# Starting two score tiles with four 32-row products of the maxima, projecting values ahead of the output product, and splitting the head of an attention and feed-forward kernel

### Which function is being tuned?

```python
# x: (4, 1024, 128), 16 heads of 64; w_q, w_k, w_v: (128, 1024); w_proj: (1024, 128)
q, k, v = (split_heads(x @ w) for w in (w_q, w_k, w_v))
attn = softmax(einsum('bnqd,bnkd->bnqk', q, k) * 64 ** -0.5)
o = einsum('bnqk,bnkd->bnqd', attn, v)              # heads joined again: (4, 1024, 1024)
y = layernorm(o @ w_proj + b_proj + x, 1e-6) * ln_gamma + ln_beta
x = layernorm(x + y, 1e-5)
h = silu(x @ dequant(w_gate).T) * (x @ dequant(w_up).T)   # hidden size 384
out = layernorm(x + h @ dequant(w_down).T, 1e-5)
```

### Which lines change?

The maxima of the first 512 queries are also put on rows 32 and 96 of a new tile `m_side`, by two more DMAs for each pair. Steps 0 and 1 of a pair now begin, rather than end, with the subtraction of the maxima: `begin_scores` issues four products of 32 rows each, two for each step, into four banks. It waits for the slots of both steps, thus for Q's low part and for the copy of V. Inside a pair, `project_values` now comes ahead of `project_o`, the first tile of the maxima ahead of `begin_scores`, and the second one behind step 1. In the head the first turn of x, its split, the first projections and the copies of q and k go by halves, and the first eight tiles of maxima are ordered by the half of the keys. In the last group the down product of the hidden blocks waits a little less.

```diff
+MAX_ROWS = ((slice(0, 32), slice(64, 96)), (slice(32, 64), slice(96, 128)))
+        m_side = [sb(f"m_side{s}", [128, GROUP], F16) for s in range(2)]
...
+                    if c == 0:
+                        sp.dma_start(m_side[n % 2][64 * h + 32:64 * h + 33, :].rearrange("a (t n) -> a t n", n=128),
+                                     max_rows[0][KT // 2 * h:KT // 2 * (h + 1), :]).then_inc(m_here[n % 2], 16)
...
-            split_x(0)
+            for c in range(2):
+                half = slice(c * GROUP, (c + 1) * GROUP)
+                act.wait_ge((x0_turned, x_turned)[c], 1)
+                act.activation(x_split[:, 0, 0, half], x_ps[0][:, half], ACT.Copy).then_inc(x0_high, 1)
...
             def score(p, step, absent):
...
-                ring_free(p, f"S{step}", absent)
+                if step >= 2:
+                    ring_free(p, f"S{step}", absent)
...
+                begun = step < 2
                 for t, (k, q) in enumerate(((k_hi, q_hi), (k_lo, q_hi), (k_hi, q_lo))):
                     for h in range(2):
-                        pe.matmul(dst[:, h * 512:(h + 1) * 512], k[s][ROWS[h], keys], q[s][ROWS[h], queries],
-                                  start=t == 0, stop=False)
-                if kt == 0:
-                    pe.wait_ge(m_here[s], p.second(64, 32 * (c + 1)))
+                        mm = pe.matmul(dst[:, h * 512:(h + 1) * 512], k[s][ROWS[h], keys], q[s][ROWS[h], queries],
+                                       start=t == 0 and not begun, stop=begun and t == 2)
+                if begun:
+                    mm.then_inc(scores, 1)
+                    return
+                if step == KT:
+                    pe.wait_ge(m_here[s], p.second(96, 96))
...
+            def begin_scores(p, absent):
+
+                s = p.parity
+                ring_free(p, "S0", absent)
+                ring_free(p, "S1", absent)
+                pe.wait_ge(m_here[s], p.second(96, 64))
+                for step, m in ((0, m_tile), (1, m_side)):
+                    dst = ring_of(f"S{step}")
+                    for h in range(2):
+                        rows = MAX_ROWS[step][h]
+                        pe.matmul(dst[:, h * 512:(h + 1) * 512], ones[rows, :], m[s][rows, 0:GROUP],
+                                  start=True, stop=False)
...
-            first_project(0, head_q, q_proj)
-            first_project(1, head_k, k_proj)
+            first_project(0, head_q, 0, head_half)
+            first_project(1, head_k, 0, head_half)
+            first_project(1, head_k, 1, k_proj)
...
             def pair(p, behind, last):
...
+                if not last and behind:
+                    ring_free(p, "V", absent)
+                    project_values(w_n, x_n, ring_of("V"))
                 if behind == 2:
                     pe.wait_ge(o_kept, p.times(2))
                     pe.wait_ge(m_rows, p.times(2, 1))
                     project_o(r, late)
-                if not last and behind:
-                    ring_free(p, "V", absent)
-                    project_values(w_n, x_n, ring_of("V"))
+                max_tiles(p, HALF)
+                begin_scores(p, absent)
                 for step in range(STEPS):
-                    if step < KT:
+                    if 2 <= step < KT:
                         max_tiles(p, HALF + step)
-                    elif not last:
+                    elif step >= KT and not last:
                         max_tiles(n, step - KT)
                     score(p, step, absent)
+                    if step == 1:
+                        max_tiles(p, HALF + 1)
...
-                    pe.wait_ge(h_ready, g * HB + max(j, 1) + 1)
+                    pe.wait_ge(h_ready, g * HB + j + 1)
```

More of the change, by code:

```diff
@@ L169, in attention_ffn_program @@
         w_scaled = sem("w_scaled")
+        x0_turned = sem("x0_turned")
+        x0_high = sem("x0_high")
+        x0_low = sem("x0_low")
+        head_half = sem("head_half")
+        head_kept = sem("head_kept")
         x_based = sem("x_based")
@@ L405, in place_max @@
                 if n < 2:
-                    sp.wait_ge(padded, 3)
+                    sp.wait_ge(padded, 5)
                 else:
@@ L572, in keep_max_rows @@
                     before = n.number - 1
-                    act.wait_ge(m_here[before % 2], before // 2 * 64 + 32 * (c + 1))
+                    act.wait_ge(m_here[before % 2], before // 2 * 96 + 64 + 32 * c)
                 act.activation(max_rows[c][:, :], turned_ps[c][0:KT, 0:128], ACT.Copy).then_inc(m_rows, 1)
@@ L614, in _ @@
             act.activation(w_split[:, 0, 0:4:2, :], w0_stage[:, 0:2, :], ACT.Copy, scale=W_SCALE).then_inc(w0_high, 1)
-            split_x(0)
+            for c in range(2):
+                half = slice(c * GROUP, (c + 1) * GROUP)
+                act.wait_ge((x0_turned, x_turned)[c], 1)
+                act.activation(x_split[:, 0, 0, half], x_ps[0][:, half], ACT.Copy).then_inc(x0_high, 1)
             act.wait_ge(w0v_loaded, 16)
             act.activation(w_split[:, 0, 4, :], w0_stage[:, 2, :], ACT.Copy, scale=W_SCALE).then_inc(w0_high, 1)
-            keep_q(start, head_q)
-            keep_k(start, head_k, True)
+            low, high = slice(0, GROUP), slice(GROUP, 2 * GROUP)
+            act.wait_ge(head_half, 1)
+            act.activation(q_hi[0][:, low], head_q[:, low], ACT.Copy, scale=Q_SCALE).then_inc(head_kept, 1)
+            act.wait_ge(head_half, 2)
+            act.activation(k_hi[0][:, low], head_k[:, low], ACT.Copy, scale=1 / W_SCALE).then_inc(head_kept, 1)
+            act.wait_ge(k_proj, 1)
+            act.activation(k_hi[0][:, high], head_k[:, high], ACT.Copy, scale=1 / W_SCALE).then_inc(k_high, 1)
+            act.wait_ge(q_proj, 1)
+            act.activation(q_hi[0][:, high], head_q[:, high], ACT.Copy, scale=Q_SCALE).then_inc(q_high, 1)
             for at, k in enumerate((1, 0, 2)):
@@ L784, in ring_free, with max_tiles @@
                     pe.wait_ge(exped, p.times(STEPS, int(before[1:]) + 1))
-            def max_tiles(n, m, first=False):
+            def max_tiles(n, m):
                 qt, half = m // 2, m % 2
-                if m == 0 and not first:
+                if m == 0:
                     pe.wait_ge(q_high, n.times(1, 1))
@@ L794, in max_tiles @@
                     if 2 <= n.number <= B:
-                        pe.wait_ge(x_low, n.number)
-                if m == 1 and not first:
+                        pe.wait_ge(x_low, n.number - 1)
+                if m == 1:
                     pe.wait_ge(o_kept, n.times(2, -1))
@@ L880, in _, with first_project @@
             start = Pair(pe, 0, 0)
-            turn_x(0)
+            pe.wait_ge(x_loaded[0], 16)
+            for t in range(KT):
+                mm = pe.transpose(x_ps[0][:, t * 128:(t + 1) * 128], x_tok[:, t * D:(t + 1) * D], ident[:, :])
+                if t == KT // 2 - 1:
+                    mm.then_inc(x0_turned, 1)
+            mm.then_inc(x_turned, 1)
             w0, x0 = w_split[:, 0, :, :], x_split[:, 0, :, :]
-            def first_project(k, dst, done):
+            def first_project(k, dst, c, done):
+                half = slice(c * 512, (c + 1) * 512)
@@ L887, in first_project @@
                 for t, (wp, xp) in enumerate(((2 * k, 0), (2 * k + 1, 0), (2 * k, 1))):
-                    pe.wait_ge((w0_high, w0_low, x_low)[t], 1)
                     if t == 0:
[L890 to L893, removed]
-                mm.then_inc(done, 1)
-            first_project(0, head_q, q_proj)
@@ L897, in _ @@
-            first_project(1, head_k, k_proj)
-            pe.wait_ge(q_high, 1)
-            pe.wait_ge(k_high, 1)
+                        pe.wait_ge(w0_high, 1)
+                        pe.wait_ge(x0_high, c + 1)
+                    if t == 1:
+                        pe.wait_ge(w0_low, 1)
+                    if t == 2 or k == 1:
+                        pe.wait_ge(x0_low, c + 1)
+                    mm = pe.matmul(dst[:, half], w0[:, wp, :], x0[:, xp, half], start=t == 0, stop=t == 2)
+                mm.then_inc(done, 1)
@@ new lines, in first_couple @@
+            def first_couple(m):
+                qt, half = m % (HALF // 2), m // (HALF // 2)
+                if m >= 2:
+                    pe.wait_ge(row_max, m - 1)
+                for h in range(2):
+                    mm = pe.matmul(couple_of(m)[:, h * 512:(h + 1) * 512], q_hi[0][ROWS[h], qt * 128:(qt + 1) * 128],
+                                   k_hi[0][ROWS[h], half * 512:(half + 1) * 512], start=True, stop=True)
+                mm.then_inc(max_scores, 1)
+            first_project(0, head_q, 0, head_half)
@@ L900, in _ @@
+            first_project(1, head_k, 0, head_half)
+            first_project(1, head_k, 1, k_proj)
             w1 = w_split[:, 1, :, :]
             for m in range(HALF):
-                max_tiles(start, m, True)
+                if m == 0:
+                    pe.wait_ge(head_kept, 2)
+                if m == HALF // 2:
+                    pe.wait_ge(k_high, 1)
```

(31 more changed lines are left out.)

### What does the profiler show before the change?

The page is one execution under the profiler, slowest core; times in us unless marked ns, Lnnn a source line. Parts: engine busy times, 40 slices in busy tenths (PEclk is TensorE's granted clock), DMA queues, the critical chain, the costliest instruction groups (busy, mean ns, idle before and its releaser), DMA issues.

```text
span 1318.3 us, 24092 instructions
## 1 busy us (share of the span) xinstructions
PE 1290.1 (98%) x9561; PEld 567.8 (43%) x9561; DVE 1051.6 (80%) x1066; ACT 824.3 (63%) x978; POOL 1180.7 (90%) x542
## 2 busy tenths in 40 slices
PE   5999999999999999999999999999999999999997
PEld 2434444434444443444444444444443444444365
DVE  5677788887788888877787798878778888888865
ACT  4575665566556656675665766566556765666654
POOL 5888889999999999999999999999999999999732
PEclk8999999999999999999999999999999999999999
DMA  4000000000000000000000000000000000000011
GB/s 141 4 18 3 19 20 20 20 20 17 4 20 20 20 20 20 18 4 19 20 19 20 20 20 8 13 19 19 20 20 19 18 4 19 20 19 20 19 42 41
DMA packets 40448, 27.84 MB, mean 21 GB/s; under 512 B 21904, under 2 KB 35856, under 8 KB 40336
## 3 DMA queue, kind: packets, MB, share of 16 engines
q1 hardware_dynamic: 40048, 26.17, 7.7%
q10 hardware_dynamic: 288, 0.13, 0.0%
HBM read 23.53 MB, written 2.36 MB: 20 GB/s over the span
## 4 chain that ended last, share of the span: by engine, by line
PE 87%; POOL 4%; DVE 4%; DMA 2%; ACT 1%; issue 1%; SPq 1%; POOLq 0%; ACTq 0%; DVEq 0%
PE ps L857 32%; PE ps L837 23%; PE ps L817 8%; PE ps L842 8%; PE ps L754 6%; PE ps L876 4%; POOL prob_sum L484 3%; PE ps L762 3%; PE ps L868 1%; DVE prob_sum L1207 1%; DMA sum_t<-row_sum 1%; DVE tile_max L1076 1%; POOL rstd L498 1%; DVE parts L1228 1%; SPq L386 1%
## 5 line engine op out<-in xcount | busy, mean ns | idle before, releaser
L484 POOL TENSOR_TENSOR prob_sum<-prob_sum,probs 128x1024 f32<-128x1024 f32 (+1 forms) x384 | 979.1, 2550 | 54.8 <-POOL prob_sum L484 0.9
L1076 DVE TENSOR_REDUCE tile_max<-ps 128x2 f32<-128x1024 f32 x512 | 586.1, 1212 | 89.0 <-PE ps L817 87.8
L588 ACT ACTIVATE probs<-ps 128x1024 f32<-128x1024 f32 x512 | 523.5, 1023 | 55.1 <-PE ps L842 30.2
L857 PE MATMUL ps<-probs,v_slot 128*64 128x512 f32 x2048 | 457.2, 595 | 0.0
L857 PEld LDWEIGHTS ps<-probs,v_slot 128*64 128x64 f32 x2048 | 164.9, 137 | 243.5 <-issue 223.0
L817 PE MATMUL ps<-k_hi,q_hi 64*128 64x512 f16 x1024 | 196.3, 380 | 5.7 <-DVE tile_max L1076 3.6
L837 PE MATMUL ps<-q_hi,k_hi 64*128 64x512 f16 x1024 | 194.5, 376 | 0.7 <-ACT probs L588 0.7
L837 PE MATMUL ps<-q_lo,k_hi 64*128 64x512 f16 x1024 | 194.3, 376 | 0.0
L842 PE MATMUL ps<-m_tile,ones 64*128 64x512 f16 x1024 | 194.3, 376 | 0.0
L837 PE MATMUL ps<-q_hi,k_lo 64*128 64x512 f16 x1024 | 194.3, 376 | 0.0
L595 ACT ACTIVATE o_raw<-ps 128x512 f32<-128x512 f32 x64 | 38.2, 597 | 234.4 <-PE ps L857 234.4
(11 more groups left out here) (100 smaller groups left out, 910.6 us busy)
## 6 DMA issues: line engine op xcount, KB each, us to landing
row_inv<-inv_dram SPq DMA_DIRECT2D x64, 256.0 KB, 3.8
x_tok<-in_L_attn_x_dram SPq DMA_DIRECT2D x4, 512.0 KB, 8.2
m_tile<-max_rows SPq DMA_DIRECT2D x128, 1.0 KB
wp_slot<-in_L_attn_w_proj_dram SPq DMA_DIRECT2D x32, 64.0 KB, 1.9
sum_t<-row_sum SPq DMA_DIRECT2D x128, 2.0 KB, 1.8
out_dram<-x_split SPq DMA_DIRECT2D x7, 256.0 KB, 2.3
probs<-in_L_attn_w_k_dram SPq DMA_DIRECT2D x1, 512.0 KB, 5.2
probs<-in_L_attn_w_q_dram SPq DMA_DIRECT2D x1, 512.0 KB, 5.9
```

The source lines that it names most:

```text
L484: pool.tensor_tensor(tot, a, probs[:, kt, heads, :], ALU.add).then_inc(summed, 1)
L588: act.activation(probs[:, step % KT, :, :], ring_of(f"S{step}").rearrange("p (h n) -> p h n", h=2), ACT.Exp).then_inc(exped, 1)
L857: mm = pe.matmul(o_ps[c][ROWS[h], :], v_slot[p.parity][:, kt, ROWS[h]], probs[:, kt, h, :], start=kt == 0, stop=kt == KT - 1)
L1076: dve.tensor_reduce(tile_max[m // HALF][:, at // 2::KT // 2, at % 2], couple_of(m).rearrange("p (h n) -> p h n", h=2), AX_X, ALU.max).then ...
```

### How fast was the old version?

| what | value |
|---|---|
| median of 3 runs | 1320.72 us (1320.23 to 1321.83) |
| the profiled execution: its time, its span | 1320.13 us, 1318.3 us |
| PE busy | 1290.1 us, 98% of the span |
| DVE, ACT, POOL busy | 1051.6, 824.3, 1180.7 us (80%, 63%, 90%) |
| one steady pair, 601.1 to 639.1 us | 38.0 us, PE busy 37.90 to 38.00, granted clock 1.00 |
| PE waits in all for: DVE maxima; K's low part before the K product; x's and k's high parts on ACT | 3.6; 1.7; 1.2 and 1.2 us |
| PE wait of the values product for K's low part, the longest | 1.1 us, once |
| first score tile of the maxima starts | 14.56 us |

### Faster or slower?

The kernel now needs 4.2% more time.

The changed kernel took 1376.47 us (1375.82 to 1376.92, 4 runs) beside 1320.79 us of the kernel before: a ratio of 1.0419, 95% interval 1.0405 to 1.0434. It is slower by 55.7 us. The profiled execution has a span of 1374.4 us (1318.3 before).

A forecast was written before the change was run, and what follows sets the result against it. The prediction took PE, never standing still in a steady 38.0 us pair, to bound the kernel. 29 pairs x 2.0 = 58 us more, less 2.5 us of the head, gave 1376 us; it predicted 1374 us, between 1345 and 1386 us.

The forecast's parts named there:

- The direction and the time: Whole kernel: slower, 1374 us, between 1345 and 1386 us; chance of slower 0.90, within 0.2% 0.03, faster 0.07.
- V would wait 1.25 us for K's low part: Start of a pair: V, moved ahead, ready at 603.73, would wait about 1.25 us, until 604.98, for DVE.
- The maxima would start 2.2 us late, and the pair lose 2.0 us: Later output product delays add_y; maxima start near 609.6 instead of 607.38; less 0.2 us slack, 2.0 us for each pair.
- The forecast's milder case: DVE catches up and only V's wait counts: 29 x 1.25 - 7 - 2.5 = 27 us more, 1348 us.
- A saving of 0.22 us for each pair by the four 32-row products, lost in the wait: Four products replace two couples by one if side by side: 0.22 us, 7 us over 32 pairs, lost ahead of the wait.
- The ways to a faster kernel that counted 7 us for it: V does not wait, maxima on time: 7 us of products and 2.5 us of head won, 1311 us; chance of faster 0.07.
- 2.5 us from the head: Head, where PE waits 7.7 us in all for maxima, halves and K's low part: halves win an estimated 2.5 us.

### Why was the prediction right, and what it sized wrongly?

**The direction and the time: right.** 1374 us were forecast, in a range of 1345 to 1386 us, and 1376.5 us were measured beside 1320.8 us before. The main cause is the new order at the start of a pair, the values product ahead of the output product: that edit alone, made in the kernel before, took 1380.8 us against 1321.0 us.

**V would wait 1.25 us for K's low part: right.** K is kept as two f16 parts, high and low. V is written where K lies in PSUM, so VectorE must first have made K's low part. In the changed kernel V started 1.24 us behind the place in the order that it took over (604.97, where the output product had started at 603.73; here and below, times of the changed kernel are given on the clock of the kernel before, by letting the K product of one pair begin at the same time in both). The output product had filled that time; it needs neither K nor Q of the next pair.

**The maxima would start 2.2 us late, and the pair lose 2.0 us: right.** VectorE goes through its work in a fixed order and adds the output product to y before it takes the maxima. The later output product pushed that addition from 606.12 to 608.36 and the maxima from 607.38 to 609.50, 2.1 us later; the weighing product (probabilities times V), which needs the seventh of them, came 1.97 us later in the median pair, 57.1 us over 29 pairs. With the new order alone and an addition of 64 columns instead of 1024 (the rest of the sum left out), the loss fell from 1.97 to 1.31 us for a pair and the time from 1380.8 to 1357.6 us: V's wait makes two thirds, and the displaced addition one third. The forecast's milder case, in which VectorE catches up and only V's wait counts, did not happen.

**A saving of 0.22 us for each pair by the four 32-row products, lost in the wait: the size was wrong, the outcome not.** There was no saving to lose. The forecast let the four products, two score steps' subtraction of the maxima, take the time of one couple (two 64-row products side by side), 0.22 us, in place of two. They cost PE (TensorE) 0.32 us, and the couple ahead of them advanced PE by 0.33 us instead of 0.22 us: 0.65 us for all. Two couples of 64 rows in the same place took 0.65 us too, and the kernel with these couples ran 1376.0 us, the changed one 1376.5 us. This is the step that failed: it took the products' side by side running as a full gain and left out the change to 32 rows and back. The ways to a faster kernel that counted 7 us for it were 7 us too hopeful.

**2.5 us from the head (the work ahead of the first pair) by halves: too small.** With the split head and the shorter wait of the last group alone, the kernel took 1316.0 us against 1321.0 us; the first weighing product came 3.9 us earlier and the pairs gave nothing back, and no trace shows a gain from the last group. Over all traces with and without the split head the difference is 3.4 us on average. The 7.7 us of TensorE's waits from which the 2.5 us were estimated also hold 1.4 us that do not lie in the head: three waits for maxima, at 288, 707 and 1125 us.

**Left out: the first pair that has V but no output product.** There V had waited for K before the change as well, so the forecast counted nothing. It lost 1.57 us: the four products wait for the copy of V, with no output product to cover that copy (they start 0.10 us behind its end, and TensorE stands still for 0.84 us), and the second tile of the maxima comes only behind the two steps. With the values product put back behind the output product in all pairs, each lost these 1.57 us, and the kernel took 1364.8 us. So the change holds two ways to be late, and they overlap: the order costs 2.0 us for a pair, and without it the wait for the PSUM slots of score steps 0 and 1 ahead of step 0, with the second tile of the maxima behind step 1, costs 1.57 us. Undoing the order gives back only 11.6 us of the 55.7 us.

The sum by the trace is 57.1 + 1.6 - 4.0 us and 1.2 us of small shifts; the two errors of size, 1.5 us in the head and 1.6 us in that pair, cancel, and that the total came so close is luck.

### What carries over to other kernels?

When an engine never stands still, look at what each product hides before it is moved: the output product here covered the time in which VectorE made what V waited for, and its own result fed the addition that stands ahead of the tightest chain. Follow a delay through the fixed order of the next engine, since 1.24 us of wait became 1.97 us there; and before waits are joined (both slots ahead of the first of two steps), check what covers the later of the two, and what is made to stand behind it.

### What did the runs show of the hardware?

Four products of 32 rows started within 0.01 us of each other, and the next product followed 0.32 us behind the first of them; two couples of 64 rows in their place took 0.43 us. So the four ran side by side, but they did not advance PE by the 0.22 us of one couple, and the couple ahead of them advanced it by 0.33 us, where ahead of two couples it was 0.22 us. Going to the 32-row form and back thus costs 0.2 us in all, read from the 29 pairs with both products in either kernel, which agree to 0.01 us. The half ahead of the four products is measured as such; the 0.1 us behind them could also be their own. The Trainium skill says, in "TensorEngine Tiling (Array Packing)", section "Key Properties", that changing the tiling mode drains the TensorE; by that rule there is a drain on either side of the four products, and the trace agrees, with 0.1 us ahead of them and 0.1 us behind. Together these eat the 0.22 us that packing two couples into one could give.
